# Masking the query-key maxima on VectorE, folding the key weights on GpSimd, scaling the norm on ScalarE, and another order of steps, in an 8-core two-block transformer kernel

## The chip, the cores and the metric

The kernel runs on all 8 cores of one Trainium2 chip, as one program per core with no traffic between cores. Each core has one sequence of the batch of four and one of its halves (320 rows of output, of which the first core of a pair keeps all and the second the last 192). The metric is the device time of the slowest core in microseconds, as the median over executions.

## The reference

Input x has shape (4, 512, 128). The reference computes a layer norm of x, the "main" attention over the normed x, and beside it a two-layer "window" transformer over the normed x, and returns x plus both. Cut to what the change touches:

```python
# main attention, 8 heads of 16, T = 512, on the normed x
scores = einsum('bhqd,bhkd->bhqk', q, k) * 16 ** -0.5
scores += head_scales[h] * (q[..., :3] . head_dirs[h]) * (k[..., :3] . head_dirs[h])
scores = where(causal, scores, -inf)
out = softmax(scores) @ v @ Wout
# window transformer, 2 layers, 8 heads of 64, windows of 64 keys, also on the normed x
q, k, v = shift_token(x) @ wqkv ; l2norm, rotary, local attention, x += o @ wo
h = (h - mean) / sqrt(var + 1e-5) * ln_g + ln_b
h = h @ w1 + b1 ; x += (a * gelu(g)) @ w2 + b2
```

## The kernel before

Every engine's instructions are written from one list of steps, ORDER (L205 to L232). Each engine's block walks through the whole list and issues its own part of each step, so that the list fixes the order within each engine, and semaphores alone bind the engines together. A suffix "/D", "/A" or "/P" gives a step to VectorE, ScalarE or GpSimd in place of its default in FREE (L250); "@n" is the PSUM bank that TensorE fills in the step. All transfers are issued by SyncE in the order of the list's "load" steps, with the copies inside SBUF of the steps v, mqkv, split and mmaxT between them.

- Head: stats and xn norm x (tile 1 first, as load 0, then three tiles as load 1). Load 0 brings tile 1 and a 128x128 identity in one transfer (xi). The step xT transposes the tiles with the identity, VectorE and ScalarE copy the halves out (L1114, L984), and xcopy makes the unshifted copy xT. TensorE spends its waits on matmuls of zeros (FIRST_ZEROS, 15 at the start; ZEROS, 21 more before named steps) that compute nothing.
- Main attention: geo (L1126 to L1137, six VectorE instructions) folds the head scales and directions into the key weights, in the copy Wk2, which also carries the factor 16 ** -0.5. mqkv projects, split breaks queries and keys into bf16 parts that SyncE stacks. The 14 mmax steps compute scores of one or four heads in a bank and VectorE takes the negated row maximum (L1278). TensorE adds the causal mask as a further bf16 matmul of identity and mask (CAUS) on each block. Eight of these steps have 448 keys (I = 1), four 512 keys (I = 2, two heads), two hold four heads of 128 keys (I = 0). mmaxT transposes the maxima, the 16 mexp steps compute transposed scores, ScalarE's exp follows, and mpv multiplies by the values. mden and mscale divide by the sums (L1292 and L806).
- Window layers: tiles 0 to 2 are layer 0, tiles 3 to 5 layer 1. Per tile: qkv, rope (VectorE, L1185), sums, log, newton for the l2 norms, add and norm, ropeT, mask and score, max, exp, weights, wT, pv. Per layer and chunk (two chunks, of 192 and 128 columns): wo, centre, var, rstd, mlp (three parts), w2. In rstd VectorE makes hn (L1246), then scales and offsets it to hc (L1249), which mlp's matmuls read. The layer ends where w2 writes xs (L1267), from which the projections of the next layer start.

The lines that the change and the prediction touch: L205 to L232 (ORDER), L261 to L263 (the zeros), L815 to L866 (transfers), L914 to L957 (GpSimd), L969 (ScalarE's table load, at the first GELU after an exp and back), L1119 to L1137 (geo), L1246 and L1249 (norm), L1278 (maxima), and TensorE's mmax. All matmuls but the transposes have line L1309.

## Time and profile before

| what | us |
|---|---|
| median of 3 runs | 94.37 (94.13 to 104.16) |
| the profiled execution | 93.91 |
| its span on the slowest core, core 3 | 92.1 |
| spans of all cores | 91.3 to 92.1 |
| mean granted TensorE clock of all cores | 0.997 to 1.000 |

The profiled execution is one more run of the same kernel. Its time is 1.8 us more than the span, which runs from the first to the last instruction. All times in the rows are microseconds from the span's start unless marked ns.

### The profile page before, as it was taken

To read this page: it belongs to the slowest core of one execution; us is meant where nothing else is said; L and a number is where in the kernel's file an instruction comes from. 1 tells how busy PE (TensorE), PEld (TensorE's weight loads), DVE (VectorE), ACT (ScalarE), POOL (GpSimd) and SP (SyncE) were. 2 spreads that over 40 slices of the span, in tenths; PEclk is the share of its full clock that TensorE was granted. 3 is DMA by queue.
4 is the path that set the end of the run, shared out by engine and by line. 5 is a ranking of instruction groups with operands and counts; after the bars stand their busy time and mean duration, and the time that the engine had idled before them with its cause. 6 is when DMAs were issued, how large, how long until landed. Compare 5 with 4: busy or idle time off the path is not lost.

```text
span 92.1 us, 2543 instructions; the slowest of 8 cores (91.3 to 92.1 us)
## 1 busy us (share of the span) xinstructions
PE 87.1 (95%) x871; PEld 60.6 (66%) x871; DVE 75.7 (82%) x187; ACT 56.7 (62%) x176; POOL 33.7 (37%) x44
## 2 busy tenths in 40 slices
...
GB/s 49 145 210 277 256 7 121 188 113 79 129 173 125 107 193 372 24 0 7 0 0 0 3 12 99 131 280 11 11 0 119 38 0 0 0 7 0 0 0 71
DMA packets 5580, 7.73 MB, mean 84 GB/s; under 512 B 747, under 2 KB 4219, under 8 KB 5563
## 3 DMA queue, kind: packets, MB, share of 16 engines
...
q8 instruction: 7, 0.11, 0.5%
q14 instruction: 5, 0.04, 0.2%
...
## 4 chain that ended last, share of the span: by engine, by line
PE 71%; DVE 7%; DMA 7%; ACT 4%; issue 4%; POOL 2%; SPq 1%; DVEq 0%; ACTq 0%; POOLq 0%
PE ps L1309 55%; DMA first<-in_first 7%; PE ps L1383 6%; PE acc L1309 5%; PE ps L1429 5%; DVE turns L1185 3%; POOL turns L672 2%; ACT L969 1%; DVE ss L1153 1%; ACT sq L1018 1%; ACT gl L1049 1%; ACT xT L633 1%; DVE turns L663 1%; PE ps L1489 1%; DVE xs L1267 1%
## 5 line engine op out<-in xcount | busy, mean ns | idle before, releaser
L1309 PE MATMUL ps<-Wf,xs 128*64 128x128 f32 (+1 forms) x60 | 16.6, 434 | 0.7 <-DVE xs L1267 0.6
L672 POOL TENSOR_TENSOR turns<-turns,rn 128x512 f32<-128x512 f32 (+1 forms) x10 | 10.5, 1062 | 15.4 <-DVE rn L1171 15.3
L1034 ACT ACTIVATE pw<-ps,wmx 128x128 f32<-128x128 f32 (+1 forms) x40 | 13.9, 378 | 0.5 <-DVE wmx L1211 0.4
L1309 PE MATMUL acc<-zero 128*128 128x512 bf16 x36 | 11.7, 457 | 1.0 <-DVE zero L1068 1.0
L1185 DVE TENSOR_TENSOR turns<-ps,rt 128x1024 f32<-128x1024 f32 (+1 forms) x10 | 11.3, 1164 | 0.0
L1309 PE MATMUL ps<-cb 128*128 128x128 bf16 (+5 forms) x72 | 11.1, 258 | 0.0
L1018 ACT ACTIVATE sq<-ps 128x512 f32<-128x512 f32 (+1 forms) x11 | 6.2, 574 | 5.2 <-PE ps L1309 5.2
L663 POOL TENSOR_TENSOR turns<-turns 128x512 f32<-128x512 f32 x6 | 7.6, 1271 | 4.6 <-DVE turns L1185 4.6
L1309 PEld LDWEIGHTS ps<-Wf,xs 128*64 128x64 f32 (+1 forms) x60 | 6.3, 161 | 4.6 <-issue 3.5
L1034 ACT ACTIVATION_READ_ACCUMULATOR pw<-ps,wmx 128x1 f32 x40 | 8.9, 223 | 0.0
L1278 DVE TENSOR_REDUCE mmx<-ps 128x1 f32<-128x448 f32 (+2 forms) x14 | 8.7, 640 | 0.0
L953 POOL TENSOR_TENSOR rl<-vl,mhalf 128x2 f32<-128x2 f32 (+1 forms) x4 | 2.5, 630 | 16.9 <-DVE vl L1237 16.9
L1309 PEld LDWEIGHTS acc<-zero 128*128 128x128 bf16 x36 | 3.9, 114 | 6.4 <-issue 4.4
L1309 PE MATMUL ps<-hc,lay 128*128 128x192 f32 (+3 forms) x48 | 7.7, 305 | 0.0
L1057 ACT ACTIVATE pm<-ps 128x512 f32<-128x512 f32 (+1 forms) x16 | 7.5, 570 | 0.0
L633 ACT ACTIVATE pT<-ps 128x512 f32<-128x512 f32 x8 | 4.6, 604 | 4.7 <-PE ps L1429 4.6
L1256 DVE SCALAR_TENSOR_TENSOR gl<-ps,first,gl 128x192 f32<-128x192 f32 (+3 forms) x12 | 4.6, 383 | 2.9 <-ACT gl L1049 2.5
L1309 PEld LDWEIGHTS ps<-cb 128*128 128x128 bf16 (+2 forms) x72 | 5.4, 101 | 2.3 <-issue 2.0
L741 POOL TENSOR_TENSOR pw<-pw,wrec 128x512 f32<-128x512 f32 (+1 forms) x6 | 5.8, 969 | 2.6 <-DVE wrec L1218 2.6
L1153 DVE TENSOR_REDUCE ss<-sq 128x8 f32<-128x512 f32 (+1 forms) x11 | 6.8, 652 | 0.0
L1211 DVE TENSOR_REDUCE wmx<-ps 128x4 f32<-128x512 f32 (+2 forms) x12 | 6.5, 573 | 0.3 <-PE ps L1309 0.2
L1383 PE MATMUL ps<-xi,turns 128*128 128x128 f32 x42 | 6.5, 279 | 0.2 <-POOL turns L672 0.2
...
## 6 DMA issues: line engine op xcount, KB each, us to landing
...
```

Of the source, the lines that this page charges most:

```text
L663: eng.tensor_tensor(cos, cos, sin[:, :, ::-1, :], ALU.add)\
L672: eng.tensor_tensor(qk[:, b, hs, :], qk[:, b, hs, :], rn[:, b, hs].rearrange("p (h a) -> p h a", a=1).to_broadcast([P, hs.stop - hs.start, ...
L741: eng.tensor_tensor(at, at, wrec[:, b, blocks(a)].rearrange("p (c a) -> p c a", a=1).to_broadcast([P, NP, k]), ALU.mult).then_inc(made_by( ...
L1018: act.activation(sq[:, n % 2, hs, :], bank(st)[:, 0:FD * (hs.stop - hs.start)] .rearrange("p (h d) -> p h d", d=FD), ACT.Square)\
L1034: act.activation(at, src[:, keys_of(n) * c:keys_of(n) * (c + 1)], ACT.Exp, bias=wmx[:, b, k:k + 1], accum_out=wsum[:, b, k:k + 1]).then_in ...
L1057: act.activation(pm[:, k, 0:exp_width(k)], bank(st)[:, 0:exp_width(k)], ACT.Exp).then_inc(s_pm, 1)
L1153: dve.tensor_reduce(ss[:, b, hs], sq[:, b, hs, :], AX.X, ALU.add).then_inc(s_ss, 1)
L1185: dve.tensor_tensor(turns[:, b, :, hs, :], raw.rearrange("p (k h d) -> p k h d", k=1, d=FD).to_broadcast([P, 2, many, FD]), rope_table(n, ...
L1211: dve.tensor_reduce(wmx[:, b, k:k + e], src, AX.X, ALU.max, negate=True).then_inc(s_wmx, 1)
L1278: dve.tensor_reduce(mmx[:, to:to + n], src, AX.X, ALU.max, negate=True).then_inc(s_mmx, 1)
L1309: return pe.matmul(o, a, b, start=start, stop=stop)
L1383: i = pe.transpose(o[:, P * c:P * c + P], qk[:, n % 2, h:h + 2, :].rearrange("p h d -> p (h d)"), identf)
```

## The change

1. Maxima: the CAUS matmul stays only in the two I = 0 steps. In the other twelve VectorE adds a mask tile `later` to the scores and takes the minimum of the negated sum in one tensor_tensor_reduce with an accumulator output. GpSimd makes `later` once, with one memset of 128x1024 and three affine_selects, in the step xn 1.
2. Fold: geo moves to GpSimd, as six small products and sums and one more that multiplies the head scales by 4. It changes the key weights in place, with no factor 16 ** -0.5. That factor is now the scale of mexp's exp.
3. Norm: scale and offset become a step of their own, hc, by default VectorE's; three of four are ScalarE's (Identity with scale and bias).
4. Identity: GpSimd makes it with a memset and an affine_select ahead of its other memsets. Load 0 carries 64 KB in place of 128.
5. Order: a new list, with other engines for 22 of the old steps, other loads first, 10 zeros at the start and 16 later in place of 15 and 21.

```diff
+stats 0, stats 1, xn 0, xT 0@0, load 0, load 1, xcopy 0, load 2, load 3, load 5, xn 1, neg 0, qkv 0 0@1, qkv 0 1@2,
+xT 1@3, load 9, load 4, tables 0 0, geo, sums 0, rope 0 0, rope 0 1, load 6, load 11, load 8, add 0 0, norm 0 0,
+tables 0 1/D, xcopy 1/A, newton 0, add 0 1/D, norm 0 1, mqkv 0@4, rope 1 0, qkv 0 2@5, rope 1 1, tables 0 2/D,
+log 0, qkv 1 0@6, v 0, qkv 1 1@0, load 12, split 0, sums 1, add 1 0/D, newton 1, add 1 1, mask 0 0@3, mqkv 1@1,
+rope 2 0, norm 1 0, norm 1 1, ropeT 0 0@2, mask 0 1@4, ropeT 0 1@5, rope 2 1, mqkv 2@6, max 0 0, max 0 1, qkv 1 2@2,
+log 1, qkv 2 0@0, qkv 2 1@5, sums 2, add 2 0/D, newton 2, split 1, score 0, v 1, add 2 1, max 1 0, ropeT 1 0@6,
+mask 1 0@1, max 1 1, mask 1 1@0, ropeT 1 1@2, score 1, mask 2 0@6, qkv 2 2@5, norm 2 0, weights 0 0, norm 2 1/D,
+exp 0 0, mask 2 1@2, exp 0 1, ropeT 2 0/D@3, weights 1 0, log 2, v 2, exp 1 0, mmax 0 0@4, mmax 0 1@5, exp 1 1,
+weights 1 1/D, load 19, ropeT 2 1@1, mmax 0 2@3, wT 0 0/D@4, wT 1 0@0, neg 1, mmax 0 3@5, wT 1 1@1, score 2,
+tables 1 2, max 2 0, pv 0 0/D@3, exp 2 0, max 2 1, pv 1 0/D@0, mmax 0 4@4, exp 2 1, weights 2 0, mmax 0 5@1,
+weights 2 1, wo 0 0@5, mmax 0 6@3, wT 2 0/D@0, centre 0 0@6, tables 1 0, mmax 1 0@4, wT 2 1@1, load 13, var 0 0@2,
+mmax 1 1@5, mmax 1 2@3, mmax 1 3@0, load 15, pv 2 0@6, rstd 0 0@4, hc 0 0/A, mmax 1 4@2, mmax 1 5@1, wo 0 1@5,
+mlp 0 0 0@3, tables 1 1/D, mlp 0 0 1@0, centre 0 1/D@6, mlp 0 0 2@4, var 0 1@2, w2 0 0@1, hc 0 1/A, mmax 1 6@5,
+rstd 0 1@3, load 16, qkv 3 0@0, add 3 0, qkv 3 2@6, mmaxT@4, load 14, v 3/D, rope 3 0, add 4 0, mlp 0 1 0@2,
...
+mexp 1 7@4, mask 5 0@1, mask 5 1@5, max 5 0, exp 5 0, score 5, pv 3 0/D@2, weights 4 1/D, pv 3 1@6, mpv 1 0,
+max 5 1, exp 5 1, wT 4 0/D@0, mcopy 1/A, wT 4 1/D@3, weights 5 0/D, weights 5 1/D, mden 0@2, mpv 1 1, pv 4 0@4,
+wT 5 0@1, wT 5 1@6, wo 1 0@0, mden 1@3, pv 5 0@5, centre 1 0@4, rows, mscale 0, outx 0@1, wo 1 1@6, var 1 0@2,
+mscale 1, centre 1 1/D@0, outx 1@5, var 1 1@4, load 17, rstd 1 0@3, out0 0, hc 1 0, out0 1, rstd 1 1@6, mlp 1 0 0@2,
+hc 1 1/A, mlp 1 0 1@0, mlp 1 0 2@4, mlp 1 1 0@3, mlp 1 1 1@6, mlp 1 1 2@2, out 0, out 1
...
-FIRST_ZEROS = 15
-ZEROS = {("qkv", 0, 0): 3, ("qkv", 0, 1): 2, ("mqkv", 0): 5, ("qkv", 2, 2): 3, ("ropeT", 1, 0): 1, ("ropeT", 1, 1): 2,
-         ("score", 1): 2, ("ropeT", 2, 0): 1, ("ropeT", 2, 1): 2}
+FIRST_ZEROS = 10
+ZEROS = {("qkv", 0, 0): 1, ("qkv", 0, 1): 2, ("mqkv", 0): 5, ("qkv", 0, 2): 1, ("ropeT", 1, 0): 1,
+         ("score", 1): 2, ("ropeT", 2, 0): 4}
...
+        def scaled(eng, st):
+            _, l, j = st
+            eng.wait_ge(s_first, 16)
+            eng.wait_ge(s_hr, NCK * l + j + 1)
...
+            g, b = col[:, l, 0:1], col[:, l, 1:2]
+            if by(st) == "D":
+                i = eng.tensor_scalar(hc[:, chunk(j)], hn[:, chunk(j)], g, b, ALU.mult, ALU.add)
+            else:
+                i = eng.activation(hc[:, chunk(j)], hn[:, chunk(j)], ACT.Identity, bias=b, scale=g)
...
+            pool.memset(eye[:, :], 0.0).then_inc(s_eye, 1)
+            pool.wait_ge(s_eye, 1)
+            pool.affine_select(eye[:, :], eye[:, :], [[-1, P]], ALU.not_equal, 1.0, base=0, channel_multiplier=1).then_inc(s_eye, 1)
...
+                        pool.memset(later[:, :, :], 0.0).then_inc(s_later, 1)
...
+                            pool.affine_select(at, at, [[-1, rows.stop - rows.start]], ALU.is_ge, NEG, base=0,
+                                               channel_multiplier=1).then_inc(s_later, 1)
...
+                    pool.tensor_tensor(hsc[:, :], hsc[:, :], four[:, :], ALU.mult).then_inc(s_geo, 1)
+                    pool.wait_ge(s_main, 16)
+                    wk = Wm[:, D:2 * D].rearrange("p (d h) -> p h d", h=MH)
+                    pool.tensor_tensor(wdot[:, :, :], wk[:, :, 0:3], dirs[:, :, :], ALU.mult).then_inc(s_geo, 1)
...
+                    if I == 0:
+                        dve.tensor_reduce(mmx[:, to:to + n], src, AX.X, ALU.max, negate=True).then_inc(s_mmx, 1)
+                    else:
+                        dve.wait_ge(s_later, 4)
+                        if nth[st] > 1:
+                            dve.wait_ge(s_mmx, nth[st] - 1)
+                        dve.tensor_tensor_reduce(seen[:, nth[st] % 2, 0:wd], bank(st)[:, 0:wd], later[:, I - 1, 0:wd], -1.0, 3e38,
+                                                 ALU.add, ALU.min, mmx[:, to:to + n]).then_inc(s_mmx, 1)
```

In the old list the parts that the prediction compares read: "mlp 0 0 2, var 0 1, mmax 1 6, w2 0 0, mask 3 0, rstd 0 1" at the end of layer 0, "v 5/D, mcopy 0, mpv 0 1 ... mden 0, pv 3 0, pv 3 1, exp 5 0, pv 4 0/D, mscale 0/D, mpv 1 0, weights 5 0/D" in layer 1, and loads 0, 1, 2, 5, 3, 9, 4, 6, 8, 11, 12, 13, 18, 19, 15, 16, 14, 17 from first to last (now 0, 1, 2, 3, 5, 9, 4, 6, 11, 8, 12, 19, 13, 15, 16, 14, 18, 17).

## Rows read from the trace of the kernel before

**Rows 1.** view of the whole page: busy time and share of each engine

```profile
PE 87.1 (95%) x871; PEld 60.6 (66%) x871; DVE 75.7 (82%) x187; ACT 56.7 (62%) x176; POOL 33.7 (37%) x44
```

**Rows 2.** the chain that ended last, in order of time: start us, us, what

```profile
2.11 6.31 DMA first<-in_first
...
11.48 4.33 PE ps L1309 x12
...
21.66 0.75 PE acc L1309 x3
...
48.23 0.44 DVE xs L1267
```

**Rows 3.** each engine's busy us (instructions) in four stretches, from the windows view

```profile
11.45:42.60 31.15, 30.75 (x310) 19.31 (x310) 29.24 (x67) 20.96 (x71) 18.10 (x19) 1.00 0.57 121
42.60:48.80 6.20, 5.58 (x41) 4.84 (x42) 4.54 (x13) 2.48 (x5) 0.55 (x1) 1.00 0.00 0
...
62.10:77.65 15.55, 15.51 (x236) 12.16 (x237) 15.16 (x34) 13.39 (x58) 5.42 (x6) 1.00 0.10 27
77.65:89.70 12.05, 11.88 (x120) 11.04 (x118) 7.87 (x19) 5.50 (x12) 1.25 (x2) 1.00 0.01 1
```

**Rows 4.** timeline of TensorE: causal masks and zero matmuls (start us, us, engine line)

```profile
27.55 0.22 PE L1309 MATMUL ps<-cb 128*128 128x128 bf16 x1
27.61 0.35 PE L1309 MATMUL ps<-stk,stq 98*128 98x448 bf16 x1
...
35.23 0.23 PE L1309 MATMUL ps<-cb 128*64 128x64 bf16 x2
35.40 0.23 PE L1309 MATMUL ps<-stk,stq 98*128 98x128 bf16 x1
```

**Rows 5.** by line and shape: xcount | busy us, mean ns | idle before

```profile
L1034 ACT ACTIVATION_READ_ACCUMULATOR pw<-ps,wmx 128x1 f32 x40 | 8.9, 223 | 0.0
...
L672 POOL TENSOR_TENSOR turns<-turns,rn 128x512 f32<-128x512 f32 x9 | 9.8, 1099 | 7.5 <-DVE rn L1171 7.3
...
L663 DVE TENSOR_TENSOR turns<-turns 128x512 f32<-128x512 f32 x4 | 2.7, 684 | 0.0
...
L1278 DVE TENSOR_REDUCE mmx<-ps 128x1 f32<-128x448 f32 x8 | 4.7, 611 | 0.0
...
L1145 DVE TENSOR_TENSOR rest<-ps,part 128x512 f32<-128x512 f32 x1 | 0.7, 682 | 0.0
```

**Rows 6.** timeline of VectorE: the fold, two maxima, scale and offset, one norm

```profile
10.11 0.43 DVE L1114 COPY xs<-ps 64x256 f32<-64x256 f32 x1
...
10.91 0.18 DVE L1126 TENSOR_TENSOR wdot<-Wm,first 128x24 f32<-128x24 f32 x1
11.01 0.22 DVE L1127 TENSOR_SCALAR Wk<-Wm 128x128 f32<-128x128 f32 x1
...
11.99 1.00 DVE L1153 TENSOR_REDUCE ss<-sq 128x4 f32<-128x256 f32 x2
...
28.55 1.12 DVE L1278 TENSOR_REDUCE mmx<-ps 128x1 f32<-128x448 f32 x2
...
42.52 0.38 DVE L1249 TENSOR_SCALAR hc<-hn,first 128x192 f32<-128x192 f32 x1
...
64.90 0.69 DVE L672 TENSOR_TENSOR turns<-turns,rn 128x512 f32<-128x512 f32 x1
```

**Rows 7.** timeline of ScalarE: the table load under the first mlp

```profile
42.37 1.28 ACT L969 ACT_TABLE_LOAD   x1
44.48 0.42 ACT L1049 ACTIVATE gl<-ps,first 128x192 f32<-128x192 f32 x1 [0.83 <-PE ps L1309]
```

**Rows 8.** timeline of GpSimd: the head, and a product beside VectorE's

```profile
1.05 0.53 POOL L921 MEMSET mv<- 128x512 f32 x1
...
5.77 0.88 POOL L933 TENSOR_TENSOR rsx<-vpe,mhalf 128x3 f32<-128x3 f32 x1 [1.50 <-DVE vpe L1094]
...
64.94 1.55 POOL L672 TENSOR_TENSOR turns<-turns,rn 128x512 f32<-128x512 f32 x1 [1.77 <-DVE rn L1171]
```

More of the change, by code:

```diff
@@ L211 @@
-v 1, score 0, mask 1 1@0, exp 0 0, max 0 1, norm 1 0, qkv 2 2@4, norm 1 1, add 2 1, rope 2 1, ropeT 1 0@6,
-ropeT 1 1@1, norm 2 0, norm 2 1, rope 2 0, log 2, sums 2, exp 0 1, add 2 0/D, mask 2 0@3, score 1, newton 2,
-max 1 0, mask 2 1@6, max 1 1, weights 0 0, load 13, v 2, mmax 0 0@1, load 18, load 19, mmax 0 1@2, ropeT 2 0/D@4, weights 1 0,
-exp 1 0, ropeT 2 1/D@1, mmax 0 2@5, tables 1 0, load 15, weights 1 1/D, mmax 0 3@2, exp 1 1, wT 0 0@4,
-max 2 0, score 2, tables 1 1, max 2 1, wT 1 0@1, neg 1, wT 1 1@0, mmax 0 4@5, pv 0 0/D@4, pv 1 0/D@2, exp 2 0,
@@ L216 @@
-weights 2 0, mmax 0 5@1, mmax 0 6@0, weights 2 1, mmax 1 0@5, wo 0 0@4, exp 2 1, wT 2 0@3, mmax 1 1@2, load 16,
-mmax 1 2@1, centre 0 0/D@6, wT 2 1@0, tables 1 2, mmax 1 3@5, var 0 0@4, mmax 1 4@3, pv 2 0@2, rstd 0 0@1,
-mmax 1 5@6, wo 0 1@0, mlp 0 0 0@5, mlp 0 0 1@4, centre 0 1/D@3, mlp 0 0 2@2, var 0 1@1, mmax 1 6@6, w2 0 0@0,
-mask 3 0@5, rstd 0 1@4, qkv 3 0@3, qkv 3 2@2, mmaxT@1, rope 3 0, mlp 0 1 0@6, v 3, mlp 0 1 1@0, mlp 0 1 2@4, log 3,
-sums 3, qkv 4 0@1, w2 0 1@2, newton 3, qkv 4 1@3, qkv 4 2@6, add 3 0, v 4, qkv 5 0@0, mexp 0 0@4, mexp 0 1@2,
@@ L221 @@
-rope 4 0, mexp 0 2@1, mexp 0 3@6, rope 4 1, sums 4, log 4, qkv 5 1@3, add 4 1/D, mexp 0 4@4, newton 4, rope 5 1,
-ropeT 3 0@2, rope 5 0, sums 5, max 3 0, norm 3 0, mexp 0 5@1, mpv 0 0, mexp 0 6@6, load 14, mexp 0 7@4, add 4 0,
-mexp 1 0@2, norm 4 1, add 5 0/D, mexp 1 1@1, mask 3 1@3, score 3, newton 5, norm 4 0, ropeT 4 0@6, ropeT 4 1@4,
-norm 5 0/D, log 5, max 3 1, mexp 1 2@0, mexp 1 3@2, exp 3 0, max 4 0, mask 4 0@1, add 5 1, mask 4 1@6, score 4,
-exp 3 1, exp 4 0, exp 4 1, norm 5 1, qkv 5 2@4, max 4 1, weights 3 0, mexp 1 4@0, ropeT 5 0/D@2, mexp 1 5@5,
```

118 lines of the change are left out of this document (63 added, 55 removed).

## The prediction

> **What bounds the kernel now.** I read the page's busy shares first, then the chain of waits in order of time, then the busy time of the engines in stretches, and the timelines last. The page gives TensorE 95% and VectorE 82% [rows 1]. TensorE's share includes zero matmuls and overlapping records, so it alone proves nothing. The chain starts with the transfer of the scales (first) that lands at 8.42, enters TensorE at 11.48 and stays on TensorE through nearly all of layer 0. At 48.23 it hops to VectorE, whose update of xs starts layer 1 [rows 2]. The chain prefers the instruction ahead on the same engine wherever no wait ended last. So it says that TensorE had no long idle time, not that VectorE has room. The windows show that: from 11.45 to 42.60 VectorE is busy 29.24 of 31.15 us, and from 62.10 to 77.65 busy 15.16 of 15.55, with TensorE at 30.75 and 15.51 [rows 3]. These two engines run level, and work taken from one gives time only if the other can move up too. The only stretch with air in both is the first layer's norm and mlp, 42.60 to 48.80: VectorE is idle for 1.66 of 6.20 us there [rows 3]. The clock column is 1.00 in every stretch, so both are compared at 2.4 GHz.
>
> **Layer 0, TensorE's side.** Causal masks: eight matmuls of 128 columns go, 27.61 - 27.55 = 0.06 us each, 0.5 us together. The masks of the four two-head steps cost up to 35.40 - 35.23 = 0.17 us each, and by this row they are worth up to 0.7; part of it is the change of tile shape, which stays, so I take 0.3 [rows 4]. Zero matmuls: five of those at the start run before x has landed and give nothing. From the arrival of x to mqkv 0 there are 10 before and 8 after, but that stretch waits for data. After mqkv 0 there were 11 and there will be 8; three in a row take 0.75, so three fewer are 0.75 [rows 2]. mmax 1 6 and mask 3 0 move behind w2 0 0, where TensorE sat waiting for xs, so about 0.6 us leaves the path there. TensorE alone could thus reach the end of layer 0 some 0.5 + 0.3 + 0.75 + 0.6 = 2.15 us sooner, plus what the head gives.
>
> **The head.** In the new order qkv 0 1 stands ahead of xT 1 on TensorE, and the key weights (load 3) ahead of the scales (load 5). The scales landed at 8.42 [rows 2]; with 256 KB ahead of them and 64 KB fewer in load 0 I take 8.9. xT 1 follows qkv 0 1 and is copied out at about 9.9, against 10.11 [rows 6]. Its copy no longer queues behind a rope table and a rope. mqkv 0 starts at about 11.1 in place of 11.48, a gain of 0.4. Both ends: 1.2 if the key weights come early enough never to matter, and a loss of 0.5 if the scales come a microsecond late.
>
> **Identity.** GpSimd's row for a 128x512 memset is 0.53 us, so the 128x128 one is at most that. No row shows an affine_select; the nearest are 0.53 us (that memset) and 1.55 us, its longest two-input product [rows 8]. Even at the long end it is done by about 3 us, and the first transpose needs xn 0, which VectorE makes only after the statistics of all tiles; these released GpSimd at 5.77 [rows 8]. GpSimd's other memsets fit beside it. So it is hidden, with 3 us of cover, and costs its own length only beyond that.
>
> **Layer 0, VectorE's side.** A full 512-column operation has a record of 0.68 us, and two 448-column maxima with records of 0.611 follow each other so closely that both take 1.12 [rows 5, 6]. So a further operation costs about 0.07 less than its record, 0.6 for 512 columns. Leaves VectorE before w2 0 0: the fold 11.99 - 10.91 = 1.1 [rows 6]; one rope table 0.4, a half add 0.4, a full add 0.6; one key copy 0.6; one centre copy 0.3; scale and offset 0.3 (record 0.38, [rows 6]); and mmax 1 6, now behind w2 0 0, 0.6. Sum 4.3. Comes: two full adds 1.2, a full norm 0.6, two wT copies 1.2, one table 0.4. Sum 3.4. The net is -0.9.
>
> **The maximum itself.** The fused form reads scores from PSUM and the mask from SBUF. The two-input row of that kind takes 682 ns at 512 columns, and the reduction takes 611 at 448, which is the same speed [rows 5]. But it also has an accumulator output. On ScalarE each activation with such an output shows a second instruction, 40 of them at 223 ns [rows 5]. No row shows it on VectorE. Below, it costs nothing; above, 0.22 each as on ScalarE, so 0 to 2.7 us for twelve. VectorE's small operations follow each other in 0.10 us where the second waits for nothing, as the first two of the fold do at 10.91 and 11.01 [rows 6]. That is the nearest row on this engine, so I take 0.1, which is 1.2 for the twelve. The wait for `seen` costs nothing, since it looks two maxima back and VectorE works in order.
>
> The Trainium skill says the same of the engine: an operation that also writes its accumulator out is two instructions (VectorE: DVE Perf Modes, section Two Vector instructions with no wait between them). By that rule the 12 operations become 24; without it the term of 1.2 would be nothing.
>
> **Sum at the end of layer 0.** VectorE gets -0.9 + 1.2 = +0.3 of work, and starts 0.4 later. Against that stand its idle times, 1.9 + 1.66 = 3.6 us to 48.80 [rows 3]. The new order puts maxima into the norm's latency and takes the centre copy off, but xT 1 adds a wait of 0.7; I take 2.1 idle, so -1.5. Together 0.3 + 0.4 - 1.5 = -0.8 at the end of xs. TensorE's larger gain is not used, as its order waits for VectorE's copies.
>
> **ScalarE's hc.** The scale and offset of the first chunk now stand ahead of ScalarE's table load, which so waits for hn. Before, the load began at 42.37 and the GELU at 44.48, 0.83 us after the load's end [rows 7]. hn ended where VectorE's scale and offset began, at 42.52 [rows 6]; with 0.38 for hc and 1.28 for the load the GELU can start at 44.2 on the old times. So the cover is 0.3, and if the mlp comes earlier the load is what is late: that is in the 2.1 of idle time. ScalarE has room in layer 0, 20.96 of 31.15 [rows 3].
>
> **Layer 1.** Before the turn mmax 1 6 now stands between w2 0 0 and the four parts of mmaxT on VectorE: 0.6 later for mmaxT, which TensorE meets after qkv 3 0 and qkv 3 2. This takes 0.4 back. In the middle VectorE loses an add and a norm and gains an add; GpSimd takes both norms of tile 5. TensorE has the same work and stays full. From 62 on both were full; VectorE's work over the whole of layer 1 falls by about 0.9 (two products of the main output, scale and offset of one chunk beside the layer's turn and one at its end, against two more wT copies and mmax 1 6). That helps only where TensorE waits, and it waits 0.04 of 15.55 us [rows 3]. So I take -0.1. In the tail the product mscale 1 moves to GpSimd ahead of rstd's power on the same queue. It is 320 columns, some 0.7 to 1.0 us by the norm's row of 1.10 for 512 [rows 5], against 0.5 on VectorE; behind it stand rl, rstd 1 0, hn and the last mlp. pv 5 0, centre 1 0, outx and wo 1 1 lie beside it on TensorE, which is busy for 11.88 of the last 12.05 us [rows 3]. They hide it; without them it costs 0.4. I count nothing.
>
> **Sum.** -0.8 + 0.4 - 0.1 = -0.5 on the profiled execution's 93.91 (span 92.1 and 1.8 around it). The median of the runs is 94.37, 0.46 above that execution, and two of the three runs are 94.13 and 94.37. From their middle, 94.3, I come to 93.8.
>
> **A rule against the change.** GpSimd's norm at 64.94 took 1.55 us, against a mean of 1.10 of its nine; from 64.90 VectorE ran a norm of its own with two SBUF inputs [rows 5, 6, 8]. The new order puts norm 2 1 on VectorE beside norm 2 0 on GpSimd, and adds on VectorE beside the fold. Each such meeting costs GpSimd 0.5; the tile 2 meeting is followed by ropeT 2 0, which VectorE itself copies. I count it as 0.5 on one side of the range and nothing in the sum, as VectorE has the maxima of tile 1 ahead.
>
> The Trainium skill states it so: GpSimd shares its SBUF interfaces with VectorE and they contend when VectorE has two SBUF inputs (GPSIMD Engine Reference, section 1, Specifications). The trace agrees at 64.94.
>
> **Rival 1, faster: TensorE sets the pace and VectorE's idle time goes.** For it: VectorE's 3.6 us of idle time in layer 0, and TensorE's 2.15 us of removed work. Against it: VectorE's work does not fall. Then the layer ends 0.4 + 2.15 = 2.5 us sooner, 0.3 comes back, and the time is 94.3 - 2.2 = 92.1.
>
> **Rival 2, slower: the accumulator read is serial on VectorE.** At 0.22 per maximum [rows 5] it is 2.7 in place of 1.2, all in layer 0 where VectorE is 94% busy. It decides from 0.14 us each on, where the gain of 0.5 is used up. At 0.22: 93.8 + 1.5 = 95.3. Against it: VectorE's small operations overlap.
>
> **Rival 3, slower: GpSimd is late in the head.** After its power at 5.77 to 6.65 it makes `later`: a memset of 1024 columns (twice 0.53) and three affine_selects, then the first rope table, of 0.7, which the first rope needs at about 11 behind sums 0. At 0.53 per select it is free at 9.3 and nothing is lost. At 1.55, its longest row [rows 8], it is 12.4 and the table is ready at 13.1: rope 0 0 is 2.1 late less the 0.3 that VectorE can idle unharmed, so 93.8 + 1.8 = 95.6. At 1.10, the norm's mean [rows 5], it is 94.2. It decides (0.5 lost) from some 1.15 us per select on.
>
> **How the numbers follow.** Forecast 0.45 (own range 93.1 to 94.6), rival 1 0.23, rival 2 0.17, rival 3 0.15. The predicted time is 93.8. The range reaches from 91.9, just below rival 1, to 95.6, which takes in rivals 2 and 3. 2% of the median, about what a measurement of this kernel tells from no change, is 1.9 us, so faster means below 92.5 and slower above 96.2. Most of rival 1 lies below 92.5: 0.22. Slower than 96.2 takes two of the slower cases together: 0.11. Within 2%: 0.67.
>
> **What would show it.** In the profile after: twelve fused maxima near 0.61 and 0.68 us and twelve small instructions behind them; mqkv 0 near 11.1; the last piece of xs of layer 0 ending at 47.9 (48.67 before); VectorE busy again for over 90% up to 42; 16 fewer mask matmuls; GpSimd's first rope table at about 9.1. I am wrong if the end of xs comes before 46.7 (TensorE led), if the small instructions cost 0.2 start to start, if rope 0 0 waits for GpSimd, or if layer 1, from the end of xs to the end, is more than 1 us different from before.

## The result, and the profile after

The changed kernel takes 96.56 us (median of 4 runs, 96.11 to 96.64) against 94.28 for the kernel before in the same comparison. The ratio is 1.0237, 95% interval 1.0194 to 1.0281. I had forecast 93.8 with a range up to 95.6, so the time lies above the range and on the other side. The profiled execution took 96.11 us, with a span of 94.3 on its slowest core. Some executions have cores at a lower granted clock and take longer, among them all of the kernel before in the comparison of e9 to e12 (95.31) and two of the four of e9_wo_ahead, so those four runs have no interval and are read by their stretches on cores at 1.00.

The first view is the one by core (span, mean granted clock). Before, the spans lay between 91.3 and 92.1; now they differ by 2.7 us:

```profile
core 0: 91.6 us, clock 1.000
...
core 3: 92.9 us, clock 1.000
...
core 5: 94.3 us, clock 0.982
core 6: 93.2 us, clock 1.000
core 7: 93.7 us, clock 1.000
```

Core 0 is as good as before; the time is that of the slowest. The page of core 5 (shares, then the granted clock in 40 slices), beside [rows 1]:

```profile
PE 85.0 (90%) x845; PEld 59.1 (63%) x845; DVE 74.3 (79%) x190; ACT 57.3 (61%) x177; POOL 39.2 (42%) x60
...
PEclk9995699999999999999999999999999999999999
```

Work did move: TensorE 2.1 us less, VectorE 1.4 less, GpSimd 5.5 more. But the clock row dips in the fourth and fifth slice, between 7 and 12 us. The chain of that core in order of time (start, length), beside [rows 2], begins with the other tiles of x, no longer with the scales:

```profile
1.18 4.27 DMA xtok<-in_x_rest
...
7.96 1.12 PE ps L1351 x8
9.09 0.97 PE acc L1351 x2
10.05 1.36 PE ps L1351 x2
...
13.14 0.84 PE ps L1351 x4
```

mqkv 0 starts at 13.14 where core 3 had 11.48 before. Core 5, busy times by window (TensorE, weight loads, VectorE, ScalarE, GpSimd, granted clock, DMA share, GB/s): first the head, then layer 0, the turn, the middle of layer 1 and the tail, beside [rows 3]:

```profile
4.83:7.11 2.28, 0.01 (x2) 0.04 (x2) 1.42 (x8) 0.00 (x0) 0.32 (x1) 1.00 0.84 242
7.11:9.40 2.29, 1.95 (x11) 1.01 (x12) 1.62 (x8) 0.55 (x2) 1.99 (x4) 0.58 0.99 304
9.40:12.00 2.60, 2.60 (x10) 1.42 (x9) 0.23 (x1) 0.67 (x3) 2.07 (x8) 0.71 0.58 194
```

```profile
13.11:46.10 32.99, 31.48 (x305) 20.19 (x306) 31.37 (x80) 22.23 (x72) 16.62 (x17) 1.00 0.50 111
46.10:50.10 4.00, 3.53 (x28) 2.79 (x27) 2.74 (x9) 1.31 (x4) 0.55 (x1) 1.00 0.00 0
50.88:79.85 28.97, 28.58 (x367) 20.54 (x365) 26.88 (x60) 24.97 (x82) 12.95 (x13) 1.00 0.22 61
79.85:94.30 14.45, 11.40 (x115) 10.89 (x109) 7.36 (x17) 5.34 (x12) 2.11 (x3) 1.00 0.05 12
```

After the ten zero matmuls TensorE idles for 2.3 us, and from its first transpose on the granted clock is 0.58 and 0.71, a mixture of the levels 1.2 and 2.4 GHz; between 11 and 14 us it is 1.00 again, and in every later stretch shown.

So I read each kernel by the same five marks on each of its eight cores: when mqkv 0 starts, when the first piece of xs of layer 0 ends, when mm starts, when the second reciprocal of the main output starts, and the span's end. Means over the eight cores of one profile, in us:

```
                     mqkv 0 start     mqkv 0   xs     mm to    recip.   mqkv 0   ratio to before
                     mean (latest)    to xs    to mm  recip.   to end   to end   (95% interval)
before               11.09 (11.48)    37.18    0.68   28.51    14.22    80.59
after                11.82 (13.14)    36.67    0.96   28.97    14.32    80.92    1.0237 (1.0194-1.0281)
e1_zeros_back        11.38 (11.72)    36.71    0.96   28.97    14.28    80.92    1.0099 (1.0064-1.0133)
e2_before_few_zeros  11.31 (12.42)    37.12    0.69   28.50    14.20    80.52    1.0069 (1.0052-1.0086)
e3_xT1_first         11.74 (13.15)    36.61    0.96   28.98    14.31    80.86    1.0223 (1.0170-1.0275)
e4_turn              11.41 (11.80)    36.92    0.24   29.32    14.32    80.80    1.0056 (1.0026-1.0086)
e5_scales_first      11.70 (12.19)    36.89    0.96   28.97    14.29    81.11    1.0105 (1.0070-1.0139)
e6_identity_loaded   11.22 (11.72)    36.64    0.96   28.98    14.31    80.89    1.0055 (1.0030-1.0080)
e7_maxima_alone      11.41 (11.78)    37.22    0.69   28.51    14.23    80.64    1.0019 (1.0003-1.0035)
e8_turn_mscale       11.38 (11.62)    36.94    0.24   29.35    14.51    81.03    1.0069 (1.0044-1.0095)
e13_old_layer1       11.29 (11.55)    36.77    1.54   29.39    14.17    81.87    1.0222 (1.0182-1.0261)
e14_hc_vector        11.45 (11.81)    36.65    1.99   29.03    14.19    81.86    1.0227 (1.0202-1.0251)
e15_zeros_15_1       11.13 (11.52)    36.79    0.95   28.99    14.31    81.04    1.0064 (1.0040-1.0088)
e16_bank             11.50 (11.91)    36.69    0.96   28.51    14.20    80.36    1.0004 (0.9983-1.0026)
e17_bank_before      11.18 (11.60)    37.12    0.24   28.86    14.20    80.42    1.0029 (1.0004-1.0053)
e18_zeros_13         11.23 (11.51)    36.85    0.96   28.51    14.19    80.50    0.9997 (0.9975-1.0020)
```

The rows of before and after split the loss. On the slowest core it is 13.14 - 11.48 = 1.7 us in the head and 81.16 - 80.62 = 0.5 from mqkv 0 to the end. The second part is -0.5 in layer 0, +0.3 at the turn, +0.45 in layer 1, +0.1 in the tail (these are differences of the means; the 0.2 left over is core 5's own).

### The profile page after: what moved, and what is told of

Same layout as the page of the kernel before. It is cut to its first block, busy times and chain, and to the rows that moved or that the text cites. A ratio compares the mean times of both kernels' runs of the same rounds, so it can differ in the third digit from the quotient of the medians.

```text
span 94.3 us, 2528 instructions; the slowest of 8 cores (91.6 to 94.3 us)
## 1 busy us (share of the span) xinstructions
PE 85.0 (90%) x845; PEld 59.1 (63%) x845; DVE 74.3 (79%) x190; ACT 57.3 (61%) x177; POOL 39.2 (42%) x60
## 4 chain that ended last, share of the span: by engine, by line
PE 79%; DVE 8%; DMA 5%; issue 4%; ACT 2%; SPq 0%; DVEq 0%; ACTq 0%
PE ps L1351 59%; PE acc L1351 7%; PE ps L1472 6%; PE ps L1426 5%; DMA xtok<-in_x_rest 5%; DVE oT L761 1%; DVE wmx L1250 1%; DVE bst L1143 1%; DVE mmx L1314 1%; PE ps L1532 1%; ACT xT L637 1%; ACT sq L1071 1%; DVE seen L1319 1%; DVE xs L1302 0%; SPq L842 0%
## 5 line engine op out<-in xcount | busy, mean ns | idle before, releaser
L667 POOL TENSOR_TENSOR turns<-turns 128x512 f32<-128x512 f32 (+1 forms) x6 | 7.2, 1202 | 9.3 <-DVE turns L1222 9.2
L1351 PEld LDWEIGHTS ps<-Wf,xs 128*64 128x64 f32 (+1 forms) x60 | 7.2, 177 | 4.9 <-issue 4.8
L1351 PE MATMUL acc<-zero 128*128 128x512 bf16 x26 | 8.9, 469 | 1.0 <-DVE zero L1123 1.0
L1351 PE MATMUL ps<-cb 128*128 128x128 bf16 (+4 forms) x56 | 8.3, 271 | 0.0
L1112 ACT ACTIVATE pm<-ps 128x512 f32<-128x512 f32 (+1 forms) x16 | 8.0, 556 | 0.0
L1319 DVE CUSTOM_DVE_ANT_0 seen<-ps,later 128x448 f32<-128x448 f32 (+1 forms) x12 | 7.3, 636 | 0.0
L1104 ACT ACTIVATE gl<-ps,first 128x192 f32<-128x192 f32 (+3 forms) x12 | 4.7, 392 | 3.4 <-PE ps L1351 3.1
L1426 PE MATMUL ps<-eye,turns 128*128 128x128 f32 x42 | 6.6, 279 | 0.1
L1351 PEld LDWEIGHTS ps<-hc,lay 128*128 128x128 f32 (+1 forms) x48 | 6.5, 179 | 0.1
L1351 PEld LDWEIGHTS ps<-cb 128*128 128x128 bf16 (+1 forms) x56 | 4.1, 100 | 3.2 <-issue 2.8
```

What stands on the lines that cost most here:

```text
L667: eng.tensor_tensor(cos, cos, sin[:, :, ::-1, :], ALU.add)\
L1112: act.activation(pm[:, k, 0:exp_width(k)], bank(st)[:, 0:exp_width(k)], ACT.Exp, scale=float(MD) ** -0.5).then_inc(s_pm, 1)
L1319: dve.tensor_tensor_reduce(seen[:, nth[st] % 2, 0:wd], bank(st)[:, 0:wd], later[:, I - 1, 0:wd], -1.0, 3e38, ALU.add, ALU.min, mmx[:, to:t ...
L1351: return pe.matmul(o, a, b, start=start, stop=stop)
L1426: i = pe.transpose(o[:, P * c:P * c + P], qk[:, n % 2, h:h + 2, :].rearrange("p h d -> p (h d)"), identf)
```

## The experiments

**Zero matmuls.** Two theories of the head: A, too few zeros leave TensorE idle and slow; B, the new order of loads and steps.

```
-FIRST_ZEROS = 10
-ZEROS = {("qkv", 0, 0): 1,
+FIRST_ZEROS = 15
+ZEROS = {("qkv", 0, 0): 3,
```

> The changed kernel with the zero matmuls ahead of the first transpose back at 15 (from 10) and those ahead of qkv 0 0 back at 3 (from 1); nothing else differs. Theory A (TensorE's idle time of 1.3 to 2.3 us after too few zero matmuls makes the head slow on some cores): the eight matmuls of qkv 0 0 take 0.66 us on every core, mqkv 0 starts at 10.8 to 11.5 on all eight, the first piece of xs of layer 0 ends at 47.4 to 48.2, the spans lie within 1 us of each other, and the time is 94.0 to 94.4, so the loss of 2.3 is gone. Theory B (order of the head: qkv 0 1 ahead of xT 1, key weights ahead of the scales): spans still differ by 2 us or more and the time stays above 95.8.

Measured: 1.0099. The spans lie between 91.5 and 92.8, and qkv 0 0 takes 0.66 us on all cores. Core 3 has x_rest nearly as late as core 5 of the change (its statistics begin at 5.31 us, there at 5.48). TensorE's timeline of both, first the change on core 5 from its first transpose, then e1_zeros_back on core 3:

```profile
7.11 0.30 PE L1373 MATMUL ps<-eye,xn 128*128 128x128 f32 x1 [2.27 <-DVE xn L1154]
7.24 0.38 PE L1351 MATMUL acc<-zero 128*128 128x512 bf16 x1
7.96 1.12 PE L1351 MATMUL ps<-Wf,xs 128*64 128x128 f32 x8 [0.34 <-DVE xs L1169]
9.02 1.03 PE L1351 MATMUL acc<-zero 128*128 128x512 bf16 x2
9.85 1.55 PE L1351 MATMUL ps<-Wf,xs 128*128 128x512 f32 x2
...
13.14 0.84 PE L1351 MATMUL ps<-xT,Wm 128*128 128x256 f32 x4 [0.33 <-ACT xT L637]
```

```profile
0.99 5.07 PE L1351 MATMUL acc<-zero 128*128 128x512 bf16 x15 [0.99 <-DVE zero L1123]
6.94 0.30 PE L1373 MATMUL ps<-eye,xn 128*128 128x128 f32 x1 [0.88 <-DVE xn L1154]
7.08 0.81 PE L1351 MATMUL acc<-zero 128*128 128x512 bf16 x3
7.82 0.66 PE L1351 MATMUL ps<-Wf,xs 128*64 128x128 f32 x8
8.41 0.60 PE L1351 MATMUL acc<-zero 128*128 128x512 bf16 x2
8.85 1.02 PE L1351 MATMUL ps<-Wf,xs 128*128 128x512 f32 x2
...
11.61 0.84 PE L1351 MATMUL ps<-xT,Wm 128*128 128x256 f32 x4 [0.33 <-ACT xT L637]
```

From the first transpose to mqkv 0 it is 6.0 against 4.7 us, with more zeros in the shorter one. Theory A holds for 1.3 us of the loss of 2.2; 0.9 is left.

Theory A has idle time slow the core down. The traces show two different things behind the same 1.12 us. On core 5 the ten zeros had come to full pace before the gap, and after it the granted clock fell. On cores 6 and 7 all ten zeros ran at half pace, and so did the matmuls after the gap: TensorE had never been fast. Core 7 (the zeros by tile: shortest, median and longest record in ns; then two lines of its timeline and one window):

```profile
L1351 PE MATMUL acc<-zero x10: 606/634/634, 1.0 to 4.8; 128*128 128x512 bf16 x10
...
6.86 0.45 PE L1373 MATMUL ps<-eye,xn 128*128 128x128 f32 x1 [1.42 <-DVE xn L1154]
...
7.87 1.12 PE L1351 MATMUL ps<-Wf,xs 128*64 128x128 f32 x8
...
7.87:9.70 1.83, 1.83 (x10) 1.18 (x11) 1.21 (x6) 0.38 (x1) 1.31 (x4) 1.00 0.92 249
```

At full pace a zero's record is 379 ns, as on core 5 for its last ones, and the next starts 0.21 us behind it in place of 0.43. The granted clock of core 7 reads 1.00 all along, so this start at half pace is seen in the durations alone.

The same two numbers, turned the other way in the kernel before (15 to 10, 3 to 1):

> The kernel before with 10 zero matmuls at the start in place of 15 and 1 in place of 3 ahead of qkv 0 0; nothing else differs. Theory A: some cores show 8 matmuls of qkv 0 0 in 1.1 us in place of 0.66 and mqkv 0 at 12 or later; the time rises by 1 to 2.5 us, to 95.3 to 96.8. Theory B: the zero matmuls at the start only fill idle time, and the time is 94.3 within 0.3.

Measured: 1.0069, spans up to 92.7. Two cores show 1.12 us for qkv 0 0 and one 0.94. mqkv 0 is latest, at 12.4, on a fourth, core 6, whose granted clock falls only after qkv 0 0 and is 0.50 between 9 and 11 us. A's direction, with less than its size: x landed sooner here, so TensorE idled for 1.5 us at most.

Theory B's own run moves xT 1 ahead of qkv 0 1:

```
-qkv 0 0@1, qkv 0 1@2, xT 1@3,
+qkv 0 0@1, xT 1@3, qkv 0 1@2,
```

> The changed kernel with xT 1 ahead of qkv 0 1 on TensorE, VectorE and ScalarE, as in the kernel before; zero matmuls as changed. Theory B: the copies of xT 1 no longer wait for the key weights, mqkv 0 starts at 11.2 or sooner on all cores, and the time falls by 1.5 to 2.3, to 94.3 to 95. Theory A: the slow matmuls stay; on the cores that have them mqkv 0 is at 12 or later still, and the time falls by 1 at most, to 95.6 or more.

Measured: 1.0223, the change's own ratio. Four cores show 1.12 us; mqkv 0 comes at 13.15 on one. B falls. Over the three kernels with ten zeros, 9 of 24 cores show 1.12 us; over the 17 with thirteen or fifteen, none of 136. Of the 24 cores, 18 had all ten zeros at half pace; 6 of these show 1.12 us and one 0.94, on the other 11 the pace is full by qkv 0 0. On the other 6 cores the zeros ended at full pace; the four that then idled 1.4 to 2.4 us saw the granted clock fall (three of them show 1.12 us), the two that idled 0.5 and 1.3 did not.

Which of the two cuts it is (on the changed kernel):

```
-FIRST_ZEROS = 10
+FIRST_ZEROS = 15
```

> The changed kernel with 15 zero matmuls at the start in place of 10; those ahead of qkv 0 0 stay at 1. If the length of the first row of zeros decides (TensorE idle ahead of the first transpose), this gives what e1_zeros_back gave: qkv 0 0 in 0.66 us on all cores and a ratio to before of 1.01, some 1.3 per cent below the change. If the ones ahead of qkv 0 0 decide: some cores still show 1.1 us, and the ratio is 1.02.

Measured: 1.0064, 0.66 us on all cores. The first row decides; the ones ahead of qkv 0 0 give nothing that can be measured (the interval overlaps that of e1_zeros_back).

**Transfers and identity.** Next, why the statistics that wait for x_rest begin at 4.9 us on the mean in e1_zeros_back and at 4.5 before. Theory C: the new order of transfers. Theory D: the smaller first transfer. For C, on e1_zeros_back:

```
-load 2, load 3, load 5,
+load 2, load 5, load 3,
```

> As e1_zeros_back (15 and 3 zero matmuls, the rest as changed), with the transfer of the scales (load 5) issued ahead of the key weights (load 3), as in the kernel before. The statistics of the other four tiles (they start when x_rest has landed) began at a mean of 4.9 us over the eight cores there and at 4.3 to 4.5 in kernels with the old order of transfers. Theory C (the second 256 KB of weights right behind x_rest slows it): they begin at 4.5 or sooner on the mean, mqkv 0 at 11.1 on the mean in place of 11.4, and the time is 0.3 to 0.6 below that of e1_zeros_back. Theory D (the size of load 0, now without the identity, is what differs): 4.9 stays, and the time is that of e1_zeros_back or more, as qkv 0 1 waits longer.

Measured: 1.0105; the statistics begin at 4.84 on the mean. C falls, and mqkv 0 is later, at 11.70.

In e6_identity_loaded load 0 brings the identity again, as in the kernel before:

```
-xi = sb("xi", [P, 1, D])
...
-identf = eye[:, :]
+xi = sb("xi", [P, 2, D])
...
+identf = xi[:, 1, :]
```

> As e1_zeros_back, with the identity brought by the first transfer again (128 KB in place of 64) and not made on GpSimd. Theory D: the statistics of the other tiles begin at 4.5 us or sooner on the mean over the cores in place of 4.9, and the time falls by 0.3 to 0.6. Theory C, and the prediction's word that the identity is hidden: no difference beyond 0.2 in the time, 4.9 stays.

Measured: 1.0055, statistics at 4.63. Its interval overlaps that of e1_zeros_back, so this alone tells nothing. The reverse, the identity made in the kernel before:

```
-identf = xi[:, 1, :]
...
+pool.memset(eye[:, :], 0.0)
+pool.affine_select(eye[:, :], eye[:, :], [[-1, P]], ALU.not_equal, 1.0, base=0, channel_multiplier=1)
...
+identf = eye[:, :]
```

> The kernel before with one part of the change alone: the identity is made on GpSimd and the first transfer is 64 KB in place of 128. The prediction: hidden, no difference beyond 0.2. Theory D (the statistics of the other four tiles began at a mean of 4.9 us over the six profiles with the small first transfer, and at 4.5 over the four with the large one): here they begin at 4.8 to 5.0 on the mean and the time is 0.2 to 0.5 above before.

Measured: 95.27 us against 95.31 for the kernel before, statistics at 4.63, mqkv 0 at 11.11, and 37.2 us from mqkv 0 to xs on its six cores at 1.00, as before. D falls. The statistics of x_rest begin between 3.5 and 5.8 us over cores and profiles, and the difference of the means was most likely that spread; no run shows it.

**The maxima, and what VectorE gets.** e7_maxima_alone adds to the kernel before only the mask tensor on GpSimd and, for tiles 1 and 2,

```
...
+dve.tensor_tensor_reduce(seen[...], bank(st)[:, 0:wd], later[:, I - 1, 0:wd], -1.0, 3e38,
+                         ALU.add, ALU.min, mmx[:, to:to + n])
...
-i = mm(o[:, c + own - k0:c + own - k0 + P], identb, cb[:, CAUS, :], False, True)
```

> The kernel before with one part of the change alone: GpSimd makes the mask of later keys and VectorE's fused maximum adds it, in place of the sixteen causal-mask matmuls of tiles 1 and 2; order, zero matmuls, transfers and all else as before. Theory of the prediction (accumulator read costs 0.1 each, 1.2 in all, on VectorE; TensorE 0.8 less): from mqkv 0 to the end of the first piece of xs 37.2 us becomes 37.5 to 38.0, time 0.3 to 0.8 above before. Rival (the read starts together with the next instruction and costs nothing, as in the trace of the changed kernel): that stretch is 36.8 to 37.2 and the time is that of before or up to 0.4 below it.

Measured: 1.0019, and 37.22 us from mqkv 0 to xs, 37.18 before. The accumulator read is free, and the sixteen matmuls taken from TensorE give nothing either.

The fold of the key weights on GpSimd besides (on e7_maxima_alone), in the change's form, ahead of norm 0 0 in its queue; the lines show its place in the order alone:

```
-tables 0 0/D, norm 0 0, ... qkv 0 1@3, geo, load 12
+tables 0 0/D, geo, norm 0 0, ... qkv 0 1@3, load 12
```

> As e7_maxima_alone (the kernel before with the fused maxima, whose stretch from mqkv 0 to the end of xs was 37.2 us as before), and the fold of the key weights on GpSimd, which takes 1.1 us of operations from VectorE. Theory (VectorE's work sets the length of layer 0): the stretch becomes 36.1 to 36.7 and the time 0.5 to 1.1 below before. Rival (waits of the hand-written order set it, and neither engine's work alone does): 36.9 to 37.2, time within 0.3 of before.

Measured: 37.0 from mqkv 0 to xs on its four cores at a clock of 0.997 or more, so 0.2 of the 1.1 us of VectorE's operations. 95.64 against 95.31. The rival holds: in the old order neither engine's work alone sets this stretch.

**The turn.** mmax 1 6 ahead of w2 0 0 again (on e1_zeros_back):

```
-w2 0 0@1, hc 0 1/A, mmax 1 6@5,
+mmax 1 6@5, w2 0 0@1, hc 0 1/A,
```

> As e1_zeros_back, and mmax 1 6 moved back ahead of w2 0 0 (between var 0 1 and w2 0 0), as in the kernel before. Against e1_zeros_back, if VectorE's maximum at the turn is what costs: from the end of the first piece of xs to the four parts of mmaxT 0.68 us in place of 0.96 and 0.3 to 0.5 less to the second reciprocal, but xs ends 0 to 0.5 later; in all 0.3 sooner at best. If the work ahead of the second reciprocal is simply moved from behind it: no difference beyond 0.15 in the time.

Measured: xs to mm 0.24, and 0.2 more ahead of xs, 0.35 more behind mm; 0.1 in all. The theory on the turn falls: the 0.3 there is paid or given elsewhere.

mscale 1 on VectorE again (on e4_turn):

```
-mscale 1, centre 1 1/D@0,
+mscale 1/D, centre 1 1/D@0,
```

> As e4_turn, with the product mscale 1 on VectorE again in place of GpSimd. From the second reciprocal to the end e4_turn has 14.3 us and the kernel before 14.2 with 0.4 us more of TensorE's work behind it. If GpSimd's 0.86 us ahead of rstd's power is on the path: 13.8 to 14.0, and the time 0.3 to 0.4 below e4_turn. If TensorE's work there hides it, as the prediction has it: no difference beyond 0.15.

Measured: recip. to end 14.51 in place of 14.32, the other way. mscale 1 on GpSimd is hidden and spares VectorE.

wo 1 0 ahead of wT 5 1 on TensorE (on e4_turn):

```
-wT 5 0@1, wT 5 1@6, wo 1 0@0, mden 1@3,
+wT 5 0@1, wo 1 0@0, wT 5 1@6, mden 1@3,
```

> As e4_turn (15 and 3 zero matmuls, mmax 1 6 ahead of w2 0 0), with wo 1 0 ahead of wT 5 1 on TensorE, so that the transposes of wT 5 1 lie between wo 1 0 and centre 1 0, which waits for VectorE's xa made from wo 1 0. In the changed kernel TensorE waits 0.5 us for xa there; in the kernel before wT 5 0, wT 5 1 and mden 1 stood between them and it did not wait. Theory (that wait is new, and part of the 0.3 us by which the stretch from mqkv 0 to the end is longer than before): the wait is gone, that stretch falls from 80.8 to 80.3 to 80.5, and the time by 0.3 to 0.5 against e4_turn. Rival (oT for wo 1 0 comes later than it is asked for, or the work behind it is late in its turn): the wait moves, and nothing changes beyond 0.15.

Measured: 95.12 and 95.21 in its two executions at full clock (95.95 is the median of all four), and 81.68 from mqkv 0 to the end, 0.9 longer than e4_turn; 0.7 of it lies behind the second reciprocal. The waits of e9_wo_ahead on core 0, TensorE from 78 us on (what waited, for what: total, times, longest):

```profile
PE ps L1351 <- DVE xa L1268: 0.5, 1, 0.5
PE ps L1351 <- ACT pT L637: 0.4, 1, 0.4
```

The old wait stays and a new one is added. I had misread it: the xa that TensorE waits for is wo 1 1's, ahead of centre 1 1. e11_wo_ident is the same with the identity loaded:

```
...
-identf = eye[:, :]
+identf = xi[:, 1, :]
...
```

> As e9_wo_ahead, with the identity brought by the first transfer again. If both repairs add up: 0.3 to 0.5 for the wait of centre 1 0 and 0.15 to 0.4 for the head, so that the time is that of the kernel before or up to 0.3 below it. If the identity makes no difference: the same as e9_wo_ahead within 0.15.

Measured: 95.33, with mqkv 0 to the end 81.66, as long as e9_wo_ahead's 81.68, and 0.2 from that kernel's two executions at full clock. The identity makes no difference here either, and the repairs do not add up, as the first was none.

**Layer 1 as a whole.** e13_old_layer1 takes the changed order up to rstd 0 1 and from there the steps, engines and banks of the kernel before.

```
 w2 0 0@1, hc 0 1/A, mmax 1 6@5,
-rstd 0 1@3, load 16, qkv 3 0@0, add 3 0, qkv 3 2@6, mmaxT@4, ...
+load 18, load 16, mask 3 0@5, rstd 0 1@4, qkv 3 0@3, qkv 3 2@2, mmaxT@1, ...
```

> As e1_zeros_back up to the turn (the changed order of layer 0, mmax 1 6 behind w2 0 0), and from there all steps in the order, on the engines and in the banks of the kernel before; hc of layer 1 on VectorE. Theory (layer 0 of the change gains 0.5 between mqkv 0 and the end of xs, and its order of layer 1 loses 0.8 to the end, 0.3 of it at the turn): from mqkv 0 to xs 36.7, from mm to the second reciprocal 28.5 and from there 14.2, so mqkv 0 to the end is 80.2 to 80.4 where before has 80.6 and the change 80.9; the time is 0.0 to 0.4 below before. Rival (the longer layer 1 comes from what the shorter layer 0 left undone, not from its order): mqkv 0 to the end stays at 80.8 to 81.0.

Measured: 1.0222, worse. Its splice put mmax 1 6 and mask 3 0 in one bank. TensorE's timeline on core 3, then the windows of the same core:

```profile
49.71 0.24 PE L1351 MATMUL ps<-cb 64*64 64x128 bf16 x2 [1.22 <-DVE mmx L1314]
```

```profile
48.00:50.00 2.00, 0.78 (x12) 0.54 (x9) 1.53 (x3) 0.00 (x0) 0.07 (x1) 1.00 0.00 0
50.00:52.00 2.00, 2.00 (x23) 1.88 (x25) 0.92 (x5) 0.69 (x2) 0.00 (x0) 0.63 0.00 0
52.00:54.00 2.00, 2.00 (x13) 1.67 (x11) 1.22 (x1) 0.75 (x3) 0.20 (x1) 0.51 0.00 0
```

After TensorE's 1.2 us of idle time the granted clock is 0.63 and 0.51, nearly the 1.2 GHz level, here and on three other cores. Those four end at 93.3 to 94.9, the other four at 92.3 to 92.5. All eight cores idle 1.2 us there; on four the clock falls, as on core 5 in the head, here by an accident of mine.

```
-rstd 0 0@4, hc 0 0/A, ... hc 0 1/A, ... rstd 0 1@4,
+rstd 0 0@4, hc 0 0/D, ... rstd 0 1@4, hc 0 1/D,
```

> As e13_old_layer1, with hc of layer 0 on VectorE for both chunks (hc 0 1 right behind rstd 0 1) in place of ScalarE. The prediction: the scale and offset on ScalarE are covered by 0.3 us only, 0.55 us there against 0.38 on VectorE, so the table load stands behind hc. If ScalarE's hc is what starts the GELU late, from mqkv 0 to the end of xs falls by 0.1 to 0.5 from 36.7; if it is hidden, that stretch is the same within 0.1 or, as VectorE has 0.3 more to do, up to 0.4 longer.

Measured: mqkv 0 to xs 36.65 against 36.77. ScalarE's hc costs nothing and brings nothing. (The clash at the turn is in this kernel too, so only the stretch ahead of it is read.)

The splice without the clash (on e13_old_layer1):

```
-mmax 1 6@5, load 18,
+mmax 1 6@6, load 18,
```

> As e13_old_layer1, with mmax 1 6 in bank 6 in place of 5. In e13_old_layer1 mask 3 0 was to use bank 5 too and waited for VectorE's maximum of mmax 1 6, so that TensorE stood idle for 1.2 us at the turn, and four of its eight cores then showed a granted clock of 0.63 and 0.51 for some 4 us. If that idle time is the cause of both: no core shows a clock below 0.99 after the turn, from xs to mm 0.95 in place of 1.5, and from mqkv 0 to the end 80.2 to 80.5, so that the time is 0.0 to 0.4 below before. If the loss of the changed order does not lie in layer 1: mqkv 0 to the end 80.8 to 81.0, and the time 0.4 above before.

Measured: 1.0004. No core's mean clock below 0.99, mm to reciprocal 28.51 and 14.20 to the end, as before; mqkv 0 to the end 80.36. The windows of core 0:

```profile
11.79:49.38 37.59, 36.12 (x346) 23.93 (x348) 34.82 (x90) 23.52 (x75) 17.29 (x19) 1.00 0.48 102
49.38:77.87 28.49, 28.07 (x355) 20.65 (x351) 27.21 (x61) 25.23 (x84) 11.21 (x11) 1.00 0.20 57
77.87:92.00 14.13, 11.65 (x119) 10.83 (x117) 7.96 (x20) 5.29 (x12) 1.25 (x2) 1.00 0.05 13
```

So the changed layer 1 (its order, with the engines and banks that came with it) costs 80.92 - 80.36 = 0.56 us of the 0.9. Against the kernel before, e16_bank has mqkv 0 0.4 later on the mean and 0.3 more at the turn, and gains 0.5 in layer 0.

mmax 1 6 ahead of w2 0 0 as well (on e16_bank):

```
-w2 0 0@1, hc 0 1/A, mmax 1 6@6,
+mmax 1 6@6, w2 0 0@1, hc 0 1/A,
```

> As e16_bank, with mmax 1 6 ahead of w2 0 0, as in the kernel before. VectorE's maximum then delays xs by 0.2 and no longer stands ahead of mm: mqkv 0 to xs 36.9, xs to mm 0.24 to 0.68, the end the same within 0.1 or 0.2 sooner than e16_bank.

Measured: 1.0029; 80.42, the same.

Thirteen zeros at the start (on e16_bank):

```
-FIRST_ZEROS = 15
+FIRST_ZEROS = 13
```

> As e16_bank, with 13 zero matmuls at the start in place of 15. In e16_bank the fifteen end between 5.8 and 7.3 us by core (they take 0.22 or 0.43 each) and on four cores xT 0 waits for them; in the changed kernel the ten end by 5.4 and TensorE then idles 0.4 to 2.3. If 13 is between: they end by 6.5, no core shows 1.1 us for qkv 0 0, mqkv 0 starts at 11.2 on the mean in place of 11.5, and the time is 0.1 to 0.4 below e16_bank, a ratio of 0.996 to 1.000. If it is too few, on cores where x lands late TensorE idles over 1 us, some show 1.1 us for qkv 0 0, and the ratio is 1.003 to 1.012.

Measured: 0.9997. mqkv 0 comes at 11.23, 0.3 sooner, and qkv 0 0 takes 0.66 us on all cores. Against e16_bank the intervals overlap fully. Neither version beats the kernel before by what can be measured.

## Why the prediction was wrong, step by step

**The step that failed: "five of those at the start run before x has landed and give nothing".** I priced fifteen zero matmuls by the time that they take, and found that time free. What they do is bring TensorE to its full pace and keep it busy until the first transpose. Without five of them most cores end the row still at half pace, all idle for 0.4 to 2.3 us, and on three of eight the matmuls behind go at half pace up to 10 or 11 us: on core 5 because the clock fell in the gap, on cores 6 and 7 because it had never been full. The runs show the price of the five together, not of each of the two. The forecast for mqkv 0 was 11.1; it came at 11.82 on the mean and 13.14 on the slowest core, 1.7 later than before where the head's bounds ended at 0.5 later. e1, e2, e3 and e15 show it. Price: 1.3 of 2.2 us. None of my three rivals held it. Core 5's chain now begins with x_rest in place of the scales: the transfer that the idle TensorE waits for.

**Layer 0 came out right by luck.** From mqkv 0 to xs I had 36.8; it is 36.67 on the mean. But my sum holds 1.2 for the accumulator reads, which cost nothing (e7). With that term at nothing the same sum gives -2.0 in place of -0.8 at the end of xs, and 35.6 for the stretch. So the other terms promised too much: work taken from VectorE does not come back as time one for one (e12: 0.2 of 1.1), and the 1.5 of recovered idle time was not there in full. Two errors of opposite sign met. The masks' 0.8 on TensorE, which the sum left out, is indeed worth nothing. The timeline of VectorE, two fused maxima of 448 columns with their accumulator reads, beside [rows 6]:

```profile
30.98 0.59 DVE L1319 CUSTOM_DVE_ANT_0 seen<-ps,later 128x448 f32<-128x448 f32 x1
31.50 0.09 DVE L1319 DVE_READ_ACCUMULATOR2_ANT mmx<- 128x1 f32 x1
31.50 0.62 DVE L1319 CUSTOM_DVE_ANT_0 seen<-ps,later 128x448 f32<-128x448 f32 x1
32.04 0.08 DVE L1319 DVE_READ_ACCUMULATOR2_ANT mmx<- 128x1 f32 x1
32.04 0.17 DVE L1257 RECIPROCAL wrec<-wsum 128x4 f32<-128x4 f32 x1
```

The read is there, 0.08 us, and the next operation starts at the same 31.50. From start to start it is 0.52 and 0.54, where two plain maxima took 1.12 together [rows 6]. Rival 2 is false. The Trainium skill's rule of two instructions (VectorE: DVE Perf Modes, section Two Vector instructions with no wait between them) agrees with the count of this trace; the row shows that the second costs no time here.

**The identity** is done at 1.47 us against a first transpose at 5.9 to 7.3 by core, and e10 finds no difference: right. **GpSimd in the head**, beside [rows 8]:

```profile
1.18 0.29 POOL L937 TENSOR_SCALAR_AFFINE_SELECT eye<-eye 128x128 f32<-128x128 f32 x1 [0.24 <-POOL eye L935]
...
8.72 1.05 POOL L964 TENSOR_SCALAR_AFFINE_SELECT later<-later 128x128 f32<-128x128 f32 x3
9.86 0.72 POOL L653 TENSOR_TENSOR rt<-first 128x256 f32<-128x256 f32 x1
```

0.35 per select, below the low end that I allowed, and rope 0 0 starts at 13.48 on that core: rival 3 is false. The contention of the rule against the change is there, but not where I put it. Norm 2 0 takes 1.04 us at 28.37, as VectorE's norm 2 1 comes only at 29.49; that one meets the product of the weights on GpSimd, which takes 1.40 in place of 1.04:

```profile
29.49 0.66 DVE L676 TENSOR_TENSOR turns<-turns,rn 128x512 f32<-128x512 f32 x1
...
L745 POOL TENSOR_TENSOR pw<-pw,wrec x1: 1397/1397/1397, 29.7 to 29.7; 128x512 f32<-128x512 f32 x1
```

The 0.5 that I set beside the sum for such a meeting is 0.36 here; what it costs the kernel is not shown.

**ScalarE's hc** (timeline of core 5, beside [rows 7]):

```profile
43.87 0.55 ACT L784 ACTIVATE hc<-hn,first 128x192 f32<-128x192 f32 x1 [0.16 <-DVE hn L1285]
44.43 1.28 ACT L1022 ACT_TABLE_LOAD   x1
45.99 0.42 ACT L1104 ACTIVATE gl<-ps,first 128x192 f32<-128x192 f32 x1 [0.27 <-PE ps L1351]
```

0.55 where I took 0.38; the load ends 0.27 ahead of the GELU, whose cover I had put at 0.3. Hidden, as e14 confirms.

**Rival 1** (TensorE leads) is false: 80.92 from mqkv 0 to the end is longer than before.

**Layer 1 was mis-sized.** I counted 0.4 back and -0.1, so +0.3 from xs to the end; it is 44.25 - 43.41 = +0.84. At the turn it is 0.28, not 0.4; in the middle +0.46, where I had argued that the work is the same. Two waits can be named: 0.2 for mm at the turn, and this one in the tail (TensorE's timeline, core 5), on the xa of wo 1 1:

```profile
83.54 0.46 PE L1351 MATMUL ps<-xa,cf 128*128 128x128 f32 x2 [0.54 <-DVE xa L1268]
```

The 0.46 ahead of the reciprocal is at least in part other work: on core 0, from mm to that reciprocal, the trace has 44 products of pv where it had 32 before, and 21 of qkv where it had 26. Why the tail does not give that back beyond the 0.5 of this wait I have not separated; e16 shows the total for the layer, 0.56 from mqkv 0 to the end, not its parts. That mscale 1 is hidden on GpSimd was right (e8).

What stays open: why of the cores whose ten zeros were all at half pace some were at full pace after the gap (core 3, idle for 1.9 us, kept 0.66) and others not (core 6, idle for 1.1); and why mqkv 0 is up to 0.4 later on the mean in most of the repaired versions than in the kernel before, beside the spread of x_rest's landing.
